# A GNN layer on one core: fifty node tiles finished inside the edge loop, and the residual of the others added in the tail by GpSimd

## Chip, cores and metric

One core of a Trainium2 chip runs the whole layer as one program. The metric is the device time of one execution in microseconds (us); lower is better. The profile is of one execution of the same program, with the span counted from its first to its last instruction.

## The reference

`x` is 12,500 nodes x 256 features, and there are 200,000 edges, sorted by destination, with 500 relation types. Cut to what matters:

```python
h = jnp.maximum(_layernorm(x, axis=-1), 0.0)
m = clifford_linear(h[src] * rel[edge_type], msg_w, msg_b)
m = m * gate[:, :, None]                      # a sigmoid per relation
norm = jnp.maximum(deg_src[src] * deg_dst[dst], 1.0) ** (-0.5)
h_agg = jax.ops.segment_sum(m * norm[:, None, None], dst, num_segments=num_nodes)
h_out = clifford_linear(h + h_agg, upd_w, upd_b)
return x + h_out.reshape(num_nodes, -1)
```

The destinations are `12500 * u**2` for uniform `u`, sorted, so low node numbers come early and get many edges. All arithmetic is float32 in value.

## The kernel before, in words

Nodes are held in 98 tiles of 128 (the last has 84 nodes). `acc`, in SBUF, has 98 tiles of 258 columns: 256 features, a bias weight and the in-degree. The kernel has three blocks, one after the other, with a barrier between them.

**Block 1, `prepare`.** It loads `x` into `acc`, counts source degrees with one-hot matmuls (VectorE builds the one-hots, 98 rounds), normalizes rows, and works through 49 pairs of tiles: TensorE turns and multiplies them with the update weights (`turn` L631, `multiply` L643), ScalarE copies the product to `base_row` (L424), GpSimd adds the residual `x_row` (`add_x`, L550), and SP stores the sum to `base_out` (L308), after loading the next `x_row` (L299). When the degrees are known (about 232 us), VectorE (L744) and ScalarE (L431) scale the 14 lots of seven tiles, and SP (L314) and ScalarE's queue (L435) store them to the table `h_tab`. SP's queue is in program order: each `store_lot` stands between `store_pair` and `load_row` of the pairs. GpSimd clears `acc` (L555) once lots are stored; VectorE derives the groups' tile numbers and a flag, L754 to L776. The flag picks the fast path of the loop, or a general one when a group of 768 edges spans more than 128 nodes.

**Block 2, `stage_4`, the edge loop.** 131 steps of 12 chunks of 128 edges, in four quarters `q` of three chunks. GpSimd issues 12 indirect gathers a step (`hrow`, L904), two steps ahead at most, since `hrow` has two buffers. For a quarter TensorE does 24 one-hot matmuls that pick the relation rows (`relate`, L1006) into `ps_rel[q % 2]`; VectorE multiplies by the gathered rows (L1091), ScalarE copies the high part (L942), VectorE subtracts it for the low part (L1095); TensorE sums both into nodes with 6 matmuls (`add`, L1025); every six chunks VectorE adds the sum into two tiles of `acc` (L1109). `relate` of quarter q waits for `low_ready` of quarter q-2. ScalarE also builds the one-hots of the relations (L949, L957). The loop body holds two steps, called a pair below.

**Block 3, `stage_5`, the tail.** For each of the 98 tiles: ScalarE copies the row (L1277), TensorE transposes it (L1291, two instructions), ScalarE copies it back (L1282), TensorE multiplies by `w_agg` (L1299, four instructions in the trace), VectorE adds the bias part (L1325) and the scaled product (L1329); SP loads `base_out` (L1244) and GpSimd's queue stores `out` (L1255, L1265), in lots of three or four tiles with buffers for 14 tiles. At its start SP first loads `w_agg` from DRAM (L1238), and ScalarE takes a square root (L1273).

Of the kernel before, what the change touches and what calls it, by code (L numbers as in the profile page):

```python
# [27 lines left out]
ds = bass.ds  # L28
# [23 lines left out]
def hold(eng, passed):  # L52


    eng.sem_inc(passed, 1)  # L55


class Sizes:


    def __init__(self, n, e, r):
# [15 lines left out]
        self.FLAT = self.NT * COUNT  # L77
        assert self.NT % 14 == 0 and self.NP <= 16000 and r <= 2048
        assert self.FLAT * P >= e and self.STEPS > 4 and 0 < self.FULL < P and self.KT > 1


def prepare(nc, z, io, dram, t):

    ctx = ExitStack()
    with ctx:
# [20 lines left out]
        EARLY = 4  # L106
        SECOND = 68
# [22 lines left out]
        bad = sb("bad", [P, 1], F32)  # L130

# [10 lines left out]
        w_agg = sb("w_agg", [P, 2, D], F32)  # L142
# [27 lines left out]
        ps_pair = ctx.enter_context(nc.psum_tensor("ps_iota", [P, 512], F32))  # L170
# [32 lines left out]
        bias_ready = sem("bias_ready")  # L203
        rel_zero = sem("rel_zeroed")
# [40 lines left out]
        with nc.Block() as block:  # L245
            @block.sync
            def _(sp):
# [44 lines left out]
                sp.wait_ge(w_ready, 2)  # L292
                sp.dma_start(dram["w_agg"].rearrange("h p d -> p h d"), w_agg[:, :, :]).then_inc(stored, 16)

                def load_row(pair):
                    s = pair % 2
                    at_least(sp, x_added, pair - 1)
                    if pair < PAIRS - 1:
                        sp.dma_start(x_row[:, s, :, :], io["x"][pair * (2 * P):(pair + 1) * (2 * P), :].rearrange(  # L299
                            "(t p) d -> p t d", p=P)).then_inc(x_row_in[s], 16)  # L300
                    else:
                        sp.dma_start(x_row[:, s, 0, :], io["x"][pair * (2 * P):pair * (2 * P) + P, :]).then_inc(x_row_in[s], 16)
                        sp.dma_start(x_row[0:z.LAST, s, 1, :], io["x"][z.NP - P:z.N, :]).then_inc(x_row_in[s], 16)
# [16 lines left out]
                for pair in range(PAIRS):  # L320
# [6 lines left out]
                    if pair + 2 < PAIRS:  # L327
                        load_row(pair + 2)
# [6 lines left out]
                sp.wait_ge(stored, 96)  # L335

            @block.scalar
            def _(act):
# [48 lines left out]
                nc.scalar.copy(t["w_ext"][:, :], ps_b[0:1, 0:D]).then_inc(w_ready, 1)  # L387
# [88 lines left out]
                for k in range(z.KT):  # L476
# [7 lines left out]
                              gated[0:z.RL, z.KT - 1, 0:z.DX]).then_inc(stored, 16)  # L484

            @block.gpsimd
            def _(pool):
                nc.gpsimd.memset(src_i[:, z.E % z.FLAT:z.FLAT], PAD_ID).then_inc(flat_set, 1)
                for n, pad in enumerate((0, PAD_ID, 0)):
# [13 lines left out]
                               allow_small_or_imprecise_dtypes=True).then_inc(iotas_set, 1)  # L503
                nc.gpsimd.iota(t["rel_id"][:, :], [[P, z.KT]], base=0, channel_multiplier=1,
# [41 lines left out]
                def add_x(pair):  # L546
                    s = pair % 2
                    pool.wait_ge(row_ready, pair + 1)
                    pool.wait_ge(x_row_in[s], 16 * (pair // 2 + 1) + (16 if pair == PAIRS - 1 else 0))
# [31 lines left out]
                for pair in range(20, PAIRS):  # L581
                    add_x(pair)
                    if pair == PAIRS - 3:
                        clear(0)
                clear(1)
                clear(2)

            @block.tensor
            def _(pe):
# [78 lines left out]
                for pair in range(PAIRS):  # L668
# [8 lines left out]
                    multiply(pair)  # L677
                pe.wait_ge(bad_ready, 1)
# [3 lines left out]
            def _(dve):  # L682
# [65 lines left out]
                digit = late[:, z.CH:z.CH + z.CH // 2].bitcast(I16)  # L748
# [5 lines left out]
                link(nc.vector.tensor_scalar(base, ps_first[:, 0:z.NG], float(z.NP - 1), 0.0, ALU.min, ALU.max))  # L754
# [17 lines left out]
                nc.vector.tensor_reduce(bad[:, :], far, AX.X, ALU.add).then_inc(bad_ready, 1)  # L772
# [6 lines left out]
def stage_4(nc, z, dram, t):  # L779

    ctx = ExitStack()
    with ctx:
# [23 lines left out]
        ps_window = ctx.enter_context(nc.psum_tensor("ps_window", [P, 512], F32))  # L806

        consts = sem("ends_set")
        zeroed = sem("acc_zeroed")
        iota_set = sem("iota_in_psum")  # L810
# [12 lines left out]
        added = [sem(f"added{g}") for g in range(2)]  # L823
# [18 lines left out]
        def over_steps(eng, step):  # L842

            for n in range(2):
                step(n, n, n // 2)
# [550 lines left out]
```

## Time and profile before

| What | us |
|---|---|
| median of 3 runs | 2377.84 (2377.54 to 2377.86) |
| the profiled execution, its own time | 2382.44 |
| its span | 2380.7 |
| block 1 | 0 to 292.9 |
| block 2, the edge loop | 292.9 to 2261.5 |
| block 3, the tail | 2261.8 to 2380.7 |
| busy: TensorE 2248.4, VectorE 2017.1, ScalarE 1882.1, GpSimd 1658.6 | share 94%, 85%, 79%, 70% |

The block borders are read from the timeline, where an engine's first instruction after a barrier starts. Busy shares are means over three blocks with different limits, so they don't say what any one block waits for; the windows and waits further down do. A matmul's listed duration is longer than the distance to the next one, as they overlap; counts in a window give the true pace.

### The profile page before, as it was taken

The page shows a single profiled execution, that of the slowest core. Times are in us where ns is not written, and L with a number is a line of the kernel's source. Part 1 is how long each engine was busy: PE and PEld are TensorE (multiplying, and loading weights), DVE is VectorE, ACT ScalarE, POOL GpSimd, SP SyncE. Part 2 cuts the span into 40 slices and gives each one's busy share as a digit, 9 for nine tenths or more (in the row PEclk, how much of TensorE's full clock was granted, in tenths as well). Part 3 has the DMA queues.
Part 4 walks back from the last instruction along what each step waited for, and adds up shares of the span by engine and source line. Part 5 has one row for each costly group of instructions (what it writes and reads, how often), then busy time and mean ns, then how long its engine had stood idle before and what let it go on. Part 6 is the DMA issues. An engine that isn't in the chain of part 4 may idle for free. (4 is left out here: it accounts for less than half of the span.)

```text
span 2380.7 us, 54340 instructions
## 1 busy us (share of the span) xinstructions
PE 2248.4 (94%) x18531; PEld 2183.2 (92%) x18531; DVE 2017.1 (85%) x2585; ACT 1882.1 (79%) x2526; POOL 1658.6 (70%) x1726
## 2 busy tenths in 40 slices
PE   5899299999999999999999999999999999999998
PEld 4789199999999999999999999999999999999987
DVE  8898588888888888888888888888888888888877
ACT  7776488888888888888888888888888888888765
POOL 6733477777777777777777777777777777777612
PEclk9999699999999999999999999999999999999999
DMA  9345955544455555445544554455544545555466
GB/s 309 99 145 152 277 132 132 131 132 131 132 131 132 132 131 132 131 131 131 131 131 132 131 132 131 132 131 132 131 130 130 132 131 132 131 132 131 110 222 214
DMA packets 257465, 341.15 MB, mean 143 GB/s; under 512 B 34325, under 2 KB 203891, under 8 KB 257423
## 3 DMA queue, kind: packets, MB, share of 16 engines
q0 software_dynamic: 78624, 218.57, 34.7%
q1 hardware_dynamic: 173215, 116.80, 16.9%
q10 hardware_dynamic: 5584, 5.24, 0.8%
q8 instruction: 25, 0.41, 0.1%
q14 instruction: 17, 0.14, 0.0%
HBM read 299.93 MB, written 40.55 MB: 143 GB/s over the span
## 5 line engine op out<-in xcount | busy, mean ns | idle before, releaser
L904 POOL DMA_INDIRECT hrow<-h_tab,idx x1563 | 1481.7, 948 | 482.4 <-issue 475.5
L1006 PE MATMUL ps_rel<-table,one 128*128 128x258 f32 x12504 | 1609.7, 285 | 57.6 <-ACT one L957 27.9
L1006 PEld LDWEIGHTS ps_rel<-table,one 128*128 128x128 f32 x12504 | 1544.3, 190 | 79.2 <-issue 75.3
L1091 DVE TENSOR_TENSOR ps_rel<-ps_rel,hrow 128x771 f32<-128x771 f32 x521 | 503.2, 966 | 244.9 <-DMA hrow<-h_tab,idx 158.2
L942 ACT CAST high<-ps_rel 128x771 fp32r<-128x771 f32 x521 | 419.3, 805 | 339.4 <-DVE ps_rel L1091 337.3
L949 ACT ACTIVATE one<-typ_b,rel_id 128x768 fp32r<-128x768 f16 x783 | 676.2, 930 | 2.9 <-DMA typ_b<-typ_row 2.9
L957 ACT ACTIVATE one<-one 128x2304 fp32r<-128x2304 f32 x261 | 556.7, 2133 | 0.0
L1095 DVE TENSOR_TENSOR low<-ps_rel,high 128x771 fp32r<-128x771 f32 x521 | 501.0, 962 | 29.9 <-ACT high L942 2.7
L1025 PE MATMUL ps_sum<-high,member 128*128 128x258 f32 x1563 | 397.9, 283 | 2.4 <-DVE acc L1109 2.4
L1025 PE MATMUL ps_sum<-low,member 128*128 128x258 f32 x1563 | 396.7, 282 | 0.0
L1025 PEld LDWEIGHTS ps_sum<-high,member 128*128 128x128 f32 x1563 | 297.0, 190 | 2.6 <-issue 2.6
L1025 PEld LDWEIGHTS ps_sum<-low,member 128*128 128x128 f32 x1563 | 295.0, 189 | 0.0
L1076 DVE TENSOR_SCALAR one<-typ_b,rel_id 128x768 fp32r<-128x768 f16 x261 | 261.9, 1003 | 3.8 <-DMA typ_b<-typ_row 3.8
L1082 DVE TENSOR_TENSOR member<-ps_window,place 128x768 fp32r<-128x768 f32 x261 | 247.2, 947 | 0.0
L1109 DVE SCALAR_TENSOR_TENSOR acc<-ps_sum,mask,acc 128x258 f32 x522 | 229.4, 481 | 4.2 <-PE ps_sum L1025 1.9
L550 POOL TENSOR_TENSOR work<-work 128x512 f32<-128x512 f32 x49 | 66.4, 1355 | 106.7 <-ACT work L424 88.4
L692 DVE TENSOR_TENSOR one_lo<-ps_iota,src_lo 128x2048 bf16<-128x2048 int16 x98 | 118.8, 1212 | 8.1 <-PE ps_deg L605 7.9
L605 PE MATMUL ps_deg<-one_hi,one_lo 128*128 128x98 bf16 x1568 | 91.3, 217 | 27.4 <-DVE one_hi L696 27.4
L605 PEld LDWEIGHTS ps_deg<-one_hi,one_lo 128*128 128x128 bf16 x1568 | 83.9, 102 | 32.7 <-DVE one_hi L696 31.6
L1299 PE MATMUL ps_final<-w_agg_back,a_tile 128*128 128x256 f32 x392 | 102.0, 384 | 0.0
L643 PE MATMUL turn<-upd_k,work 128*128 128x256 f32 x392 | 96.3, 390 | 0.0
L696 DVE TENSOR_TENSOR one_hi<-ps_iota,src_hi 128x1568 bf16<-128x1568 int16 x98 | 94.2, 961 | 0.0
(127 smaller groups left out, 917.4 us busy)
## 6 DMA issues: line engine op xcount, KB each, us to landing
typ_b<-typ_row SPq DMA_DIRECT2D x261, 192.0 KB
hrow<-h_tab,idx POOLq DMA_INDIRECT x1563
base_out<-work SPq DMA_DIRECT2D x49, 256.0 KB, 2.2
work<-in_x SPq DMA_DIRECT2D x48, 256.0 KB, 3.0
acc<-in_x SPq DMA_DIRECT2D x6, 1792.0 KB, 15.4
h_tab<-acc SPq DMA_DIRECT2D x10, 899.5 KB, 11.6
row<-base_out SPq DMA_DIRECT2D x14, 512.0 KB, 4.1
out<-done_row POOLq DMA_DIRECT2D x14, 512.0 KB, 4.8
```

Of the source, the lines that this page charges most:

```text
L605: mm = nc.tensor.matmul(ps_deg[:, 0:HI], one_lo[:, b, j, :, k], one_hi[:, b, j, :, k], start=False, stop=False)
L904: nc.gpsimd.indirect_dma_start(rows, None, dram[table], bass.IndirectOffsetOnAxis(ap=index, axis=0)).then_inc(landed, 16)
L942: nc.scalar.copy(high[:, places(q), 0:z.DX], ps_rel[q % 2][:, :, 0:z.DX]).then_inc(high_ready[q], 1)
L949: last = nc.scalar.activation(one[:, g, k, :].rearrange("p (r n) -> p r n", r=TRI), typ_b[:, g, :, 0:2 * P], ACT.Abs, bias=t["rel_id"][:, ...
L957: nc.scalar.activation(part, part.bitcast(F32), ACT.Relu, bias=1.0, scale=-1.0).then_inc(one_ready[g], 1)
L1006: mm = nc.tensor.matmul(ps_rel[q % 2][:, c, 0:z.DM], one[:, g, k, col:col + P], t["table"][:, k, a, :], start=(k == 0 and a == 0), stop=(k ...
L1025: mm = nc.tensor.matmul(ps_sum[:, 0:z.DM], member[:, odd, TRI * q + c, :], half[:, TRI * q + c, :], start=(q % 2 == 0 and c == 0 and a == ...
L1076: nc.vector.tensor_scalar(one[:, g, 0, :].rearrange("p (r n) -> p r n", r=TRI), typ_b[:, g, :, 0:2 * P], t["rel_id"][:, 0:1], None, ALU.is ...
L1082: nc.vector.tensor_tensor(member[:, odd, g * GRP:(g + 1) * GRP, :], ps_window[:, 0:WIN].rearrange("p (a w) -> p a w", a=1).to_broadcast((P ...
L1091: nc.vector.tensor_tensor(product, product, hrow[:, odd, places(q), :], ALU.mult).then_inc(msg_ready[q], 1)
L1095: nc.vector.tensor_tensor(low[:, places(q), 0:z.DX], ps_rel[q % 2][:, :, 0:z.DX], high[:, places(q), 0:z.DX].bitcast(F32), ALU.subtract).t ...
L1109: nc.vector.scalar_tensor_tensor(out=nodes, in0=ps_sum[:, 0:z.DM], scalar=t["mask"][:, n, ds(2 * i + g, 1)], in1=nodes, op0=ALU.mult, op1= ...
```

## The change

- Of the 98 node tiles, the first 50 (`FOLD`) are finished inside the edge loop, one per pair of steps, from pair `J0` = 14 to pair 63. The loop is cut into two: pairs 1 to 13 without this work and pairs 14 to 63 with it.
- For tile `c`, in the even step: ScalarE copies it out of `acc` (`stage_tile`) ahead of its first split; VectorE does three one-column instructions and `part_tile` (256 columns) at the ends of the quarters; TensorE does two transposes ahead of `relate` of quarter 2 (`turn_tile`); ScalarE copies them back (`copy_tile`) between its wait for the message and the high part of quarter 2, and takes a one-column square root (`root_tile`). In the odd step: TensorE does four products of 128 columns ahead of `relate` of quarter 0 (`multiply_tile`), and VectorE `finish_tile` ahead of the low part of quarter 0. They use free columns of `ps_rel[0]`. SP loads the tile's row of `base_out` and stores its row of `out` in the gaps between the loads of the types.
- Only tiles 0 to 49 get their residual in block 1 (`WITH_X` = 25 pairs); for the others `store_pair` waits for the product alone, and `x` isn't loaded.
- The tail has 48 tiles in four rounds of 12. SP loads `base_out` and `x` for every lot of four tiles, GpSimd adds them (`add_x`) and also issues the stores, in one program order; VectorE waits for that sum. `w_agg` and the bias row stay on the chip between blocks; an early square root at the end of block 1 leaves its table loaded.
- The flag also counts groups whose first node lies in a tile that is finished earlier.

```diff
+        self.HALF = (self.STEPS - 2) // 2
+        self.FOLD = 50
+        self.J0 = self.HALF - self.FOLD
...
+        WITH_X = z.FOLD // 2
...
-                sp.wait_ge(w_ready, 2)
-                sp.dma_start(dram["w_agg"].rearrange("h p d -> p h d"), w_agg[:, :, :]).then_inc(stored, 16)
...
-                    sp.wait_ge(x_added, pair + 1)
+                    if pair < WITH_X:
+                        sp.wait_ge(x_added, pair + 1)
+                    else:
+                        sp.wait_ge(row_ready, pair + 1)
...
-                    if pair + 2 < PAIRS:
+                    if pair + 2 < WITH_X:
                         load_row(pair + 2)
...
+                nc.scalar.activation(logit[:, 0:1], t["eps"][:, :], ACT.Sqrt)
...
-                for pair in range(20, PAIRS):
+                for pair in range(20, WITH_X):
                     add_x(pair)
-                    if pair == PAIRS - 3:
-                        clear(0)
-                clear(1)
-                clear(2)
+                for n in range(3):
+                    clear(n)
...
+        ps_tile = ps_rel[0][:, 0:2, z.DM:z.DM + P]
...
+                    with sp.Fori(z.J0 + 1, z.HALF) as j:
+                        loads(2 * j)
+                        store_tile(j - z.J0 - 1)
+                        loads(2 * j + 1)
+                        load_row(j - z.J0)
...
+                def stage_tile(c):
+                    at_least(act, tile_product, c)
+                    nc.scalar.copy(a_tile[:, :, :].rearrange("p a l -> p (a l)"), node_tile(c)).then_inc(tile_staged, 1)
...
+                        if c is not None and not odd:
+                            for half in range(2):
+                                act.wait_ge(added[half], 2 * i - 2)
+                            stage_tile(c)
                         split(i, 0)
...
+                def multiply_tile(c):
+                    pe.wait_ge(tile_copied, c + 1)
+                    for f in range(2):
+                        for a in range(2):
+                            mm = nc.tensor.matmul(ps_tile[:, f, :], a_tile[:, a, :], t["w_agg"][:, a, f * P:f * P + P], start=(a == 0), stop=(a == 1))
+                    mm.then_inc(tile_product, 1)
...
+                        if c is not None and q == 2:
+                            turn_tile(c)
+                        if c is not None and q == 0:
+                            multiply_tile(c)
...
+                def finish_tile(c):
+                    dve.wait_ge(tile_product, c + 1)
+                    dve.wait_ge(tile_chain, 4 * c + 4)
+                    node = node_tile(c).rearrange("p (a l) -> p a l", a=2)
+                    nc.vector.scalar_tensor_tensor(out=node, in0=ps_tile, scalar=tile_norm[:, 1:2], in1=node,
+                                                   op0=ALU.mult, op1=ALU.add).then_inc(tile_done, 1)
...
-        TILES = 14
-        TURN_BUFS = 7
-        LOTS = [(0, 4), (4, 7), (7, 11), (11, TILES)]
+        TILES = 12
+        TURN_BUFS = 6
+        LOTS = [(0, 4), (4, 8), (8, TILES)]
...
+                def add_x(i, n):
+                    s0, s1 = LOTS[n]
+                    pool.wait_ge(row_in[n], 32 * (i + 1) + (16 if i == L and s1 == TILES else 0))
+                    nc.gpsimd.tensor_tensor(row[:, s0:s1, :], row[:, s0:s1, :], x_row[:, s0:s1, :], ALU.add).then_inc(x_added, 1)
...
+                for n in range(len(LOTS)):
+                    add_x(0, n)
+                for i in range(L + 1):
+                    for n in range(len(LOTS)):
+                        store(i, n)
+                        if n and i < L:
+                            add_x(i + 1, n - 1)
+                    if i < L:
+                        add_x(i + 1, len(LOTS) - 1)
```

## Rows read from the trace of the kernel before

**Rows 1.** The page's chain that ended last, by line, shares of the span.
```profile
PE ps_final L1299 4%; PE ps_a_turn L1291 1%; ACT L1273 0%; ACT a_row L1277 0%; DVE done_row L1329 0%; POOL out L1255 0%; POOL out L1265 0%; DVE row L1325 0%; ACT in_norm L1273 0%; DVEq L1328 0%; POOLq L55 0%
```

**Rows 2.** Windows of the edge loop: early part, then the rest.
```profile
core 0: us, PE busy (x) PEld busy (x) DVE busy (x) ACT busy (x) POOL busy (x), PEclk, DMA share, GB/s
330.00:360.00 30.00, 30.00 (x250) 29.99 (x250) 26.29 (x33) 25.48 (x30) 22.70 (x24) 1.00 0.50 133
360.00:480.00 120.00, 119.86 (x989) 119.45 (x988) 105.78 (x133) 102.29 (x115) 90.74 (x97) 1.00 0.51 133
700.00:2220.00 1520.00, 1490.55 (x12142) 1472.33 (x12140) 1303.52 (x1618) 1256.12 (x1417) 1150.29 (x1214) 1.00 0.50 131
```

**Rows 3.** Groups between 700 and 2220 us: count, busy, mean ns, idle before.
```profile
L904 POOL DMA_INDIRECT hrow<-h_tab,idx x1214 | 1150.7, 948 | 370.0 <-issue 370.0
...
L1091 DVE TENSOR_TENSOR ps_rel<-ps_rel,hrow 128x771 f32<-128x771 f32 x405 | 391.2, 966 | 194.1 <-DMA hrow<-h_tab,idx 139.4 <-PE ps_rel L1006 52.4
L1095 DVE TENSOR_TENSOR low<-ps_rel,high 128x771 fp32r<-128x771 f32 x404 | 388.5, 962 | 20.7
L942 ACT CAST high<-ps_rel 128x771 fp32r<-128x771 f32 x405 | 325.9, 805 | 263.9 <-DVE ps_rel L1091 262.1 <-issue 0.2
```

**Rows 4.** Window of the tail's steady part; columns as in rows 2.
```profile
2272.00:2368.00 96.00, 95.98 (x527) 81.86 (x527) 77.36 (x176) 59.98 (x176) 19.07 (x25) 1.00 0.68 235
```

**Rows 5.** The chain in order of time: products six tiles apart.
```profile
2357.60 0.87 PE ps_final L1299 x4
2364.11 0.87 PE ps_final L1299 x4
```

**Rows 6.** Groups of the tail's instructions, whole span.
```profile
L1299 PE MATMUL ps_final<-w_agg_back,a_tile 128*128 128x256 f32 x392 | 102.0, 384 | 0.0
...
L1329 DVE SCALAR_TENSOR_TENSOR done_row<-ps_final,in_norm,row 128x256 f32<-128x256 f32 x98 | 47.4, 484 | 21.5 <-DVE row L1325 11.9 <-PE ps_final L1299 9.1
L1325 DVE SCALAR_TENSOR_TENSOR row<-w_ext_rows,b_norm,row 128x256 f32<-128x256 f32 x98 | 46.7, 476 | 2.3 <-DMA row<-base_out 1.6 <-issue 0.8
...
L1277 ACT COPY a_row<-acc 128x256 f32 (+1 forms) x98 | 39.7, 408 | 0.6
```

**Rows 7.** The timeline where the tail starts and where it ends.
```profile
2261.81 1.28 ACT L1273 ACT_TABLE_LOAD   x1 [4.84 <-PEq L868]
...
2266.42 0.48 DVE L1325 SCALAR_TENSOR_TENSOR row<-w_ext_rows,b_norm,row 128x256 f32<-128x256 f32 x1 [1.59 <-DMA row<-base_out]
...
2268.26 0.48 DVE L1329 SCALAR_TENSOR_TENSOR done_row<-ps_final,in_norm,row 128x256 f32<-128x256 f32 x1 [1.36 <-PE ps_final L1299]
...
2375.36 0.57 POOL L1265 DMA_DIRECT2D out<-done_row  x1
```

**Rows 8.** DMA issues by line: count, KB, median us to landing.
```profile
row<-base_out SPq DMA_DIRECT2D x14, 512.0 KB, 4.1
...
out<-done_row POOLq DMA_DIRECT2D x13, 384.0 KB, 4.1
```

**Rows 9.** DMA rate in 40 slices of 2262 to 2300 us.
```profile
GB/s 10 239 235 379 377 361 349 257 0 0 0 0 36 88 268 427 390 408 315 9 51 313 426 351 259 384 162 13 12 85 382 444 327 410 268 13 17 123 383 430
```

**Rows 10.** Single lines' durations, min/median/max: GpSimd's elementwise instructions.
```profile
L550 POOL TENSOR_TENSOR work<-work x49: 1272/1281/2816, 82.0 to 276.6; 128x512 f32<-128x512 f32 x49
...
L577 POOL TENSOR_TENSOR rel_all<-rel_all,gate_w x1: 2369/2369/2369, 151.7 to 151.7; 128x1024 f32<-128x1024 f32 x1
```

**Rows 11.** Window of the end of the first block; columns as in rows 2.
```profile
235.00:292.00 57.00, 16.76 (x70) 12.61 (x68) 37.71 (x81) 25.89 (x61) 27.89 (x9) 0.65 1.00 292
```

**Rows 12.** Waits in 230 to 295 us.
```profile
POOL work L550 <- DMA work<-in_x: 18.3, 2, 12.4
...
ACT work L424 <- DMA base_out<-work: 16.9, 4, 7.6
```

**Rows 13.** The timeline of SP's queue, then VectorE, around that block's end.
```profile
279.88 2.14 SPq L314 DMA_DIRECT2D h_tab<-acc  x2
...
292.97 0.07 DVE L1061 MEMSET high<- 128x12 f32 x1 [11.65 <-PEq L245]
```

More of the change, by code:

```diff
@@ L677, in _ @@
                     multiply(pair)
+                pe.wait_ge(deg_ready, 1)
+                nc.tensor.matmul(ps_pair[:, P:P + D], ones[0:1, :], w_ext[:, :], start=True, stop=True).then_inc(w_rows_ready, 1)
                 pe.wait_ge(bad_ready, 1)
@@ L747, in _ @@
                 far = late[:, 0:z.CH]
[L748 removed]
+                early = late[:, z.CH:z.CH + z.NG]
+                digit = late[:, z.CH + z.NG:z.CH + z.NG + z.CH // 2].bitcast(I16)
                 wide = late_hi[:, 0:z.CH]
@@ L823, in stage_4 @@
         added = [sem(f"added{g}") for g in range(2)]
+        tile_staged, tile_turned, tile_copied, tile_product, tile_chain, tile_done = (
+            sem(f"tile_{n}") for n in ("staged", "turned", "copied", "product", "vector_chain", "done"))
+        tile_root, tile_row_in, tile_out = (sem(f"tile_{n}") for n in ("in_deg_root", "row_in", "stored"))
         passed = [sem(f"passed_{n}") for n in ("pool", "sp", "dve")]
@@ L907, in fast, with step @@
                 def fast():
-                    def step(i, odd, before):
+                    def step(i, odd, before, c):
                         for q in range(live(i)):
@@ L967, in step @@
                             indices(i + 2, 0)
+                        if c is not None and not odd:
+                            root_tile(c)
                         if exists(i + 1):
@@ L1029, in add, with step @@
                         mm.then_inc(summed[q], 1)
-                    def step(i, odd, before):
+                    def step(i, odd, before, c):
                         first = isinstance(i, int) and i == 0
@@ L1173, in general, with stage_5 @@
                         group(g)
+                    with dve.Fori(0, z.FOLD) as c:
+                        clamp_tile(c)
+                        inverse_tile(c)
+                        bias_tile(c)
+                        part_tile(c)
+                        finish_tile(c)
                 fast_or_general(dve, fast, general)
-def stage_5(nc, z, dram, t, out):
+def stage_5(nc, z, io, dram, t, out):
     ctx = ExitStack()
@@ L1237, in _ @@
             def _(sp):
[L1238 removed]
                 def step(i):
                     for n, (s0, s1) in enumerate(LOTS):
+                        node = i * (TILES * P) + (z.FOLD + s0) * P
                         at_least(sp, row_done, (i - 1) * TILES + s1)
[L1243 to L1244 removed]
+                        sp.dma_start(row[:, s0:s1, :], dram["base_out"][node:node + (s1 - s0) * P, :].rearrange(
                             "(t p) d -> p t d", p=P)).then_inc(row_in[n], 16)
[L1246 to L1247 removed]
+                        if i == L and s1 == TILES:
+                            sp.dma_start(x_row[0:z.LAST, TILES - 1, :], io["x"][z.NP - P:z.N, :]).then_inc(row_in[n], 16)
+                            s1 -= 1
+                        sp.dma_start(x_row[:, s0:s1, :], io["x"][node:node + (s1 - s0) * P, :].rearrange(
+                            "(t p) d -> p t d", p=P)).then_inc(row_in[n], 16)
+                for i in range(L + 1):
                     step(i)
@@ L1301, in multiply @@
                     mm.then_inc(product, 1)
-                pe.wait_ge(ones_set, 1)
-                nc.tensor.matmul(ps_w[:, 0:D], one_row[:, :], t["w_ext"][:, :], start=True, stop=True).then_inc(w_ext_ps, 1)
-                pe.wait_ge(w_in, 16)
                 over_tiles(pe, multiply, turn, AHEAD)
@@ L1358, in gnn_layer @@
         sb(keep, "table", [P, z.KT, 2, z.DM], F32R)
-        sb(keep, "w_ext", [1, D], F32)
+        sb(keep, "w_agg", [P, 2, D], F32)
         sb(keep, "tile_id", [1, z.NG], I32)
```

246 lines of the change are left out of this document (157 added, 89 removed).

## The prediction

> **What bounds the kernel now.** I read the chain that ended last first. It covers only the tail, and TensorE's product heads it [rows 1]. So the tail is TensorE's, and its price per tile is a distance on that chain: two products six tiles apart stand 6.51 us apart, 1.085 us a tile [rows 5]; in the steady part TensorE is busy 95.98 of 96 us [rows 4]. VectorE's two instructions take 484 + 476 ns of that [rows 6].
>
> For the loop the chain says nothing, so I read windows of it. Early, 330 to 480 us, TensorE issues 250 + 989 matmuls in 150 us, that is 8.26 a us; a step has 120 of them, so 14.53 us at most, and in the fullest window, 250 in 30 us, 14.40. From 700 to 2220 us it is 12142 in 1520 us, 7.99 a us, 15.02 us a step [rows 2]. GpSimd does 1214 gathers in those 1520 us: 1.252 us each, twelve make 15.02 [rows 2, 3]. It never waits for anybody: its idle time, 370 us over 1214 gathers, 0.30 each, is all its own issue, while VectorE waits 139.4 us for gathered rows and 52.4 for TensorE [rows 3]. So GpSimd's gathers set the loop, and TensorE, though 98% busy by its modelled durations, has 15.02 - 14.45 = 0.57 us of room in a step (14.45 is my middle of 14.40 and 14.53), 1.15 in a pair.
>
> The first block I read at its end, where the DMA share is 1.00 over 57 us at 292 GB/s and TensorE is busy only 16.76 us [rows 11]. GpSimd waits up to 12.4 us for an `x_row` and ScalarE up to 7.6 for a `base_out` store, which are queued behind stores of `h_tab` [rows 12]. The last two lots leave SP at 279.9 and the next block starts at 292.97 [rows 13]. That end is a matter of bytes and of SP's order.
>
> **Tail, fewer tiles.** 50 tiles x 1.085 = **-54.2 us** [rows 5]. TensorE is the limit throughout, so all of it is on the path.
>
> **Tail, its start.** Before, the table load ran from 2261.8, VectorE had its first rows at 2266.4 and the first finished tile started at 2268.3 [rows 7]. Now the table load and the `w_agg` load are gone, which lets TensorE begin earlier, but VectorE must wait for a sum. A load of 512 KB lands 4.1 us after issue [rows 8]; `x` is the second load, with 512 KB more in front, 1.4 us at 380 GB/s [rows 9], so it lands near 2261.9 + 4.1 + 1.4 = 2267.4. GpSimd adds 1024 columns in 2.37 us [rows 10]. VectorE starts at 2269.9, 3.5 later than before, and finishes tile 0 at 2271; TensorE, two products ahead, stops meanwhile. VectorE needs 0.96 a tile and catches up a little, TensorE may restart at a lower clock. I take +3 (bounds +1 and +5).
>
> **Tail, its steady part.** Per lot of four tiles (4.34 us) GpSimd has one add of 2.37 us [rows 10] and one store issue, 0.57 for the small one at the end [rows 7], 0.8 allowed here: it fits. The loop of buffers is the finer question: a lot's loads leave when its rows of the round before are done, eight tiles or 8.68 us ahead of need. Two loads, 1 MB, need 4.1 + 1.4 = 5.5 us, then 2.4 for the add, 7.9, plus the wait behind a store issue in GpSimd's order, 0.8: 8.7, just the time there is. The third add of a round also stands ahead of the first store of the next round, which leaves some 4 us late. Bytes: 3 x 128 KB in 1.085 us are 362 GB/s, against 235 now at a share of 0.68 [rows 4], which would scale to 1.05 of the engines; but single slices reach 380 to 444 GB/s [rows 9]. I take **+2** (0 when all is hidden; +12, one us a lot, if bytes or the buffers limit).
>
> **Tail, its end.** The last lot now has three tiles left to store after the last tile's 84 KB, so 384 KB (4.1 us to landing [rows 8]) begin 0.8 us after the last row where they began before it. The last store was issued at 2375.4 for an end at 2380.7 [rows 7]. **+0.5** (0 to +2). Tail in sum: -54.2 + 3 + 2 + 0.5 = **-48.7**.
>
> **Loop, TensorE.** A tile's work is the tail's two transposes and the same products, cut into twice as many instructions of half the columns. The lower bound is the tail's price, 1.085. An upper one: an instruction of 128 columns costs as much as one of 256. The chain's four take 0.87 [rows 5], so eight take 1.74 instead, and the tile 1.96. In between lies the pitch of the relation matmuls, 14.45 / 120 = 0.12 us: ten instructions, 1.20. The halved ones have half the columns to stream, so I stay near the lower end, 1.15. A pair then takes TensorE 28.90 + 1.15 = 30.05 us, and GpSimd 30.04. The room is used up, but not exceeded. `hrow` is two steps deep, so TensorE can be late within a pair without GpSimd stopping.
>
> **Loop, the other engines.** VectorE gets `part_tile` and `finish_tile`, priced at 476 and 484 ns [rows 6], and three one-column instructions, I estimate 0.15 each: 1.4 us a pair on top of 1303.5 / 1520 x 30.04 = 25.8 [rows 2]. ScalarE gets two copies of at most 408 [rows 6] and a root, estimated 0.25: 1.07 on top of 1256.1 / 1520 x 30.04 = 24.8 [rows 2]. Neither becomes the limit. Where they stand matters more: `copy_tile` makes the high part of quarter 2 0.37 us later and `finish_tile` the low part 0.48, and `relate` two quarters on waits for it. A quarter is 14.45 / 4 = 3.61 us of TensorE, and the chain of product, high part and low part is 0.966 + 0.805 + 0.962 = 2.7 [rows 3]; the buffer is wanted 4.3 us after its `relate` ended (two sums of 6 x 0.12 and one `relate` of 24 x 0.12), so there is 1.6 us less the gaps. VectorE's own order eats part of it. I take bubbles of 0.05 a pair; with the 0.01 above, 50 pairs give **+3** (0 to +40, the latter at 1.96 a tile).
>
> SP's new loads and stores, 100 of 128 KB in 1500 us, are 13 MB, some 9 GB/s beside 131. They are costed at nothing: SP has them in the gaps, and the row is wanted three quarters after it is asked for. If that cover is gone, VectorE waits in `part_tile` and with it the low part of the next quarter. The drawn destinations let the fast path stand: tile c is closed at pair c + 14, when the sorted edges have gone at least 220 nodes past its end, worked out from the inputs.
>
> **First block.** From 235 us on, five pairs' `x` loads go (counted in SP's timeline; 4.8 of 256 KB), 1.27 MB of 57 x 292 = 16.6: 4.3 us at that rate [rows 11]. The adds go from GpSimd's order, so `clear` isn't ahead of a sum that SP waits for, and the last lots leave SP earlier than 279.9. But the same 12.9 MB of `h_tab` (98 x 128 rows of 1028 bytes) must pass. Earlier in the block VectorE's one-hots are the limit and the saved adds cost nothing there. I take **-5** (-9 if the queues stay full, -1 if only order changes). `w_agg`'s store, the longer flag and the early table load (1.28 us [rows 7]) lie beside the `h_tab` stores, which end some 10 us after VectorE's chain.
>
> **Sum.** -48.7 + 3 - 5 = -50.7 us. The profiled execution took 2382.44 with a span of 2380.7; it becomes 2331.7. The median of the runs is 4.6 lower than the profiled one, so 2377.84 - 50.7 = **2327**.
>
> **A rule against the tail.** Beside VectorE's one-hots GpSimd's 512-column add takes 1281 ns; its longest, at the end of the block, is 2816 [rows 10]. If that factor of 2.2 holds in the tail, an add of 1024 columns takes 5.2 us and a lot 6.0 instead of 4.34: 12 x 1.7 = 20 us more, 2347. VectorE's tail instructions read PSUM and one buffer each now (`w_ext` was in SBUF), as the one-hots do, so I expect 2.4. The Trainium skill (GPSIMD Engine Reference, Specifications) says that GpSimd shares its SBUF interfaces with VectorE, with contention when VectorE has two SBUF inputs or a 2-port mode; by that rule the new `bias` instruction no longer collides, and the old form would.
>
> **A rule on the tables.** The loop's pairs now hold a square root beside absolute value and ReLU. A table load takes 1.28 us [rows 7]; two in each pair would be 2.57 x 50 = 128 us of ScalarE, on 24.8 + 1.07 of 30.04 a pair, which it could hold barely, with late high parts. The Trainium skill (ScalarE: Activation LUTs, Table sets) says that cheap functions such as abs and relu are in every set, so by it none is loaded.
>
> **Rivals.** (a) *TensorE takes the loop.* Its price near 1.5 to 1.9, or bubbles of the same size, in place of 1.15: +0.4 to +0.8 a pair, +20 to +40 us, 2344 to 2364. For it: the room is 1.15 and I spend all of it. Chance 0.17. (b) *The tail is held by its loads or by GpSimd's adds*: +10 to +20, 2335 to 2347. Chance 0.15. (c) *Slower.* The tile's copies and `finish_tile` stand in the one chain that every quarter passes. If TensorE stops behind them in both steps, for more than 53.7 / 50 = 1.07 us a pair above what the room takes, the gain of the other two blocks is gone; at 1.5 us the time is 2377.84 - 53.7 + 75 = 2399. Against it: the 1.6 us worked out above. Chance 0.05. (d) *Nothing is gained in the first block*: +5, 2332, within the likeliest case's range. (e) Table loads in the loop: 2377.84 - 53.7 + 50 x 1.3 = 2389 if half of each pair's two loads is seen. Chance 0.01.
>
> **How the numbers follow.** The likeliest, 0.62, is GpSimd's pace in the loop and TensorE's in the tail; its range is 2317 to 2336. (a) and (b) reach up to 2364; the range that leaves out 2 in 10 is 2316 to 2348. Within 0.2% (4.8 us, what a measurement of this kernel can tell) lies next to nothing: 0.01; (c) and (e) give slower, 0.06 in all with what I haven't thought of; faster 0.93.
>
> **What would show it.** Gathers 1.252 us apart, back to back, in the second loop, and 15.02 us a step: right; GpSimd waiting for messages there: (a) or (c). TensorE's products in the tail 1.085 apart and 48 of them; VectorE's bias instruction waiting for GpSimd's add more than at the start: (b). The second block starting near 288. Ten TensorE instructions of a tile within 1.1 to 1.2 us. What makes the prediction wrong is a stop of TensorE in the pairs with a tile.

## The result, and the profile after

| What | before | changed |
|---|---|---|
| median, us | 2377.85 (2377.54 to 2378.36) | 2357.82 (2354.15 to 2363.06, 4 runs) |
| ratio, 95% interval | | 0.9917 (0.9897 to 0.9938) |
| span of the profiled execution | 2380.7 | 2361.2 |
| block 1 | 294.0 | 293.9 |
| block 2, the edge loop | 1967.8 | 1990.6 |
| block 3, the tail | 118.9 | 76.7 |

Here and below a block begins at SP's first load in it (`typ_b`, or the first one of the tail). The change gains 20 us; the forecast was 51, range 2316 to 2348, so the measured time lies outside it, on the slow side: faster, as forecast, but by less than half. By parts of the profiled executions:

| Part | forecast | measured |
|---|---|---|
| block 1 | -5 | -0.1 |
| edge loop | +3 | +22.8 |
| tail | -48.7 | -42.2 |
| sum | -50.7 | -19.5 |

The loop first. Windows of it after the change; they answer to rows 2:

```profile
core 0: us, PE busy (x) PEld busy (x) DVE busy (x) ACT busy (x) POOL busy (x), PEclk, DMA share, GB/s
...
360.00:480.00 120.00, 120.00 (x994) 119.99 (x993) 105.38 (x133) 102.17 (x116) 90.78 (x96) 1.00 0.51 133
700.00:2220.00 1520.00, 1513.29 (x12438) 1500.84 (x12437) 1332.96 (x1839) 1269.10 (x1543) 1142.54 (x1209) 1.00 0.52 139
```

A pair has 250 TensorE instructions now, so 12438 in 1520 us are 49.75 pairs of 30.55 us. GpSimd's 1209 gathers are 50.4 pairs, so within this window it gets 0.6 of a pair, some 1.25 steps, further ahead of TensorE. Groups and waits between 700 and 2220 us, against rows 3:

```profile
L954 POOL DMA_INDIRECT hrow<-h_tab,idx x1209 | 1143.1, 946 | 377.7 <-issue 355.4 <-ACT idx L996 22.3
...
L1217 DVE TENSOR_TENSOR ps_rel<-ps_rel,hrow 128x771 f32<-128x771 f32 x398 | 384.8, 967 | 138.1 <-PE ps_rel L1103 134.1 <-DMA hrow<-h_tab,idx 2.9
L1223 DVE TENSOR_TENSOR low<-ps_rel,high 128x771 fp32r<-128x771 f32 x399 | 382.8, 959 | 31.1 <-ACT high L1006 20.5
L1006 ACT CAST high<-ps_rel 128x771 fp32r<-128x771 f32 x399 | 321.3, 805 | 228.7 <-DVE ps_rel L1217 228.6
```

VectorE's wait for gathered rows fell from 139.4 to 2.9 us and its wait for TensorE rose from 52.4 to 134.1 [rows 3]. GpSimd, which before waited for nobody, now waits 22.3 us for indices. The bound has passed from GpSimd to TensorE. Its timeline in one pair shows what a tile costs (start, modelled duration):

```profile
1000.47 0.38 PE L1076 MATMUL ps_rel<-ident,a_tile_in_loop 128*128 128x128 f32 x2
1000.61 3.14 PE L1103 MATMUL ps_rel<-table,one 128*128 128x258 f32 x24
1003.59 0.29 PE L1122 MATMUL ps_sum<-high,member 128*128 128x258 f32 x1
...
1007.81 0.28 PE L1122 MATMUL ps_sum<-low,member 128*128 128x258 f32 x1
1008.20 1.13 PE L1083 MATMUL ps_rel<-w_agg,a_tile_in_loop 128*128 128x128 f32 x8
1009.08 3.15 PE L1103 MATMUL ps_rel<-table,one 128*128 128x258 f32 x24
1012.07 0.28 PE L1122 MATMUL ps_sum<-high,member 128*128 128x258 f32 x1
```

Starts are what counts. The two transposes take 0.14, the eight products 0.88 (1008.20 to 1009.08), and the `relate` behind each of them 2.98 and 2.99. In a step without a tile the first `relate` takes 2.94 to 2.97 and the other three 2.90. Two such starts, one pair apart, in the first loop of the same kernel:

```profile
361.41 3.12 PE L1103 MATMUL ps_rel<-table,one 128*128 128x258 f32 x24
...
390.45 3.12 PE L1103 MATMUL ps_rel<-table,one 128*128 128x258 f32 x24
```

So a pair without a tile takes TensorE 29.04 us where it doesn't stand still. Back in the pair with a tile: between the last `add`, at 1007.81 with a pitch of 0.12, and the first product at 1008.20 there is a stop of 0.27. ScalarE's timeline says why:

```profile
1004.99 0.37 ACT L986 COPY a_tile_in_loop<-ps_rel 128x256 f32<-128x256 f32 x1 [0.44 <-DVE ps_rel L1217]
1005.26 0.81 ACT L1006 CAST high<-ps_rel 128x771 fp32r<-128x771 f32 x1
1005.95 2.14 ACT L1021 ACTIVATE one<-one 128x2304 fp32r<-128x2304 f32 x1
```

The tile's copy stands ahead of the high part and of the one-hots; these end at 1008.09, and `relate` of the next quarter 0 (with the products at its head) waits for them. Before, in an early step, they ended at 442.14 and that `relate` began at 442.31:

```profile
440.01 2.13 ACT L957 ACTIVATE one<-one 128x2304 fp32r<-128x2304 f32 x1
...
442.31 1.97 PE L1006 MATMUL ps_rel<-table,one 128*128 128x258 f32 x15
```

That is 0.17 of room, for a copy of 0.37. In the steps between 360 and 480 us this distance is 0.09 to 0.32, and in those with 0.10 or less TensorE already stands still before that `relate`, mostly for 0.03 to 0.04: the room was nearly used up before the change.

The tail. SP's loads, GpSimd's first add and VectorE's first bias instruction, in the order of their starts (compare rows 7):

```profile
2284.47 0.37 SPq L1382 DMA_DIRECT2D row<-base_out  x1
2284.89 0.51 SPq L1387 DMA_DIRECT2D x_row<-in_x  x1
...
2291.18 2.33 POOL L1397 TENSOR_TENSOR row<-row,x_row 128x1024 f32<-128x1024 f32 x1 [32.54 <-DMA x_row<-in_x]
...
2293.62 0.48 DVE L1471 SCALAR_TENSOR_TENSOR row<-ps_kept,b_norm,row 128x256 f32<-128x256 f32 x1 [7.49 <-POOL row L1397]
```

VectorE starts 9.15 us into the block where it started 4.6 into it before [rows 7]. Later the chain in order of time shows two more stops, behind the pieces that begin at 2307.93 and 2341.52:

```profile
2307.93 0.37 SPq L1382
2308.34 8.88 DMA x_row<-in_x
2317.29 2.31 POOL row L1397
2319.59 6.88 DMA out<-done_row
2326.62 0.50 DVE row L1471
...
2329.25 1.52 PE ps_final L1451 x4
...
2341.52 0.53 SPq L1385
2342.10 7.18 DMA x_row<-in_x
2349.34 2.36 POOL row L1397
```

A reload of a lot is on the chain: 8.9 us to land, 2.3 for the sum, then a store that GpSimd could issue only behind that sum, and whose buffer VectorE wants again. The DMA issues by line, against rows 8 (count, KB, median us to landing):

```profile
row<-base_out SPq DMA_DIRECT2D x12, 512.0 KB, 4.8
x_row<-in_x SPq DMA_DIRECT2D x11, 512.0 KB, 6.6
out<-done_row POOLq DMA_DIRECT2D x11, 512.0 KB, 6.9
```

And block 1's end, the window of rows 11:

```profile
235.00:292.00 57.00, 20.34 (x89) 15.45 (x88) 36.24 (x89) 30.53 (x68) 16.85 (x3) 0.70 1.00 272
```

The bytes fell from 292 to 272 GB/s, 1.1 MB less, but the DMA share is 1.00 as before and VectorE begins block 2 at 292.84 instead of 292.97.

### The profile page after: what moved, and what is told of

Read it like the earlier page. It is cut to its first block and busy times, and to the rows that moved or that the text cites. A ratio compares the mean times of both kernels' runs of the same rounds, so it can differ in the third digit from the quotient of the medians.

```text
span 2361.2 us, 55364 instructions
## 1 busy us (share of the span) xinstructions
PE 2247.7 (95%) x18731; PEld 2194.0 (93%) x18731; DVE 2021.3 (86%) x2734; ACT 1880.0 (80%) x2577; POOL 1639.3 (69%) x1699
## 5 line engine op out<-in xcount | busy, mean ns | idle before, releaser
L1208 DVE TENSOR_TENSOR member<-ps_kept,place 128x768 fp32r<-128x768 f32 x261 | 247.2, 947 | 0.0
L700 DVE TENSOR_TENSOR one_lo<-ps_kept,src_lo 128x2048 bf16<-128x2048 int16 x98 | 118.7, 1211 | 7.7 <-PE ps_deg L611 7.7
L704 DVE TENSOR_TENSOR one_hi<-ps_kept,src_hi 128x1568 bf16<-128x1568 int16 x98 | 94.0, 959 | 0.0
L563 POOL MEMSET acc<- 128x9030 f32 (+2 forms) x3 | 16.9, 5617 | 97.8 <-DMA h_tab<-acc 97.8
L649 PEld LDWEIGHTS turn<-upd_k,work 128*128 128x128 f32 x392 | 72.4, 195 | 8.9
## 6 DMA issues: line engine op xcount, KB each, us to landing
h_tab<-acc SPq DMA_DIRECT2D x10, 899.5 KB, 15.5
```

Of the source, the lines that this page charges most:

```text
L1208: nc.vector.tensor_tensor(member[:, odd, g * GRP:(g + 1) * GRP, :], ps_window[:, 0:WIN].rearrange("p (a w) -> p a w", a=1).to_broadcast((P ...
```

## The experiments

The first four ran on one chip (the kernel before takes 2382.66 there), the next four on a second (2380.0), the last four on a third (2378.13). Each was timed in 3 rounds. Lengths of blocks are from the profiled executions.

**The fold alone, residual in block 1 for all tiles.**

```diff
-        WITH_X = z.FOLD // 2
+        WITH_X = z.NT // 2
-                for n in range(len(LOTS)):
-                    add_x(0, n)
```

> The fold alone: fifty tiles finished in the loop as in the changed kernel, but the residual of all 98 tiles is read and added in the first block as before, and the tail loads base_out alone. Theory (the loads of x and their sum hold the tail: in the changed kernel its 48 tiles take 76.7 us, where 48 tiles at 1.084 us and the 12.6 us of start and end of before would make 64.7): the tail falls to 65 to 67 us, the first block stays at 292.9 since leaving the loads out saved nothing there, the loop stays 23 us longer than before; 2346 to 2349 us. Rival (the tail is long for its fewer tiles and shorter buffers, not for x): 2357 us. Rival (the first block did gain from the lighter traffic): it starts the loop some us later than 292.9.

Measured 2354.22, ratio 0.9878 (0.9861 to 0.9894). Tail 62.4 us, so the residual costs the changed kernel 14.3 us there. Loop 1990.7, as in the changed kernel. The time is 5 us above the 2346 to 2349 expected, since block 2 started at 298.8 and not at 292.9: the second rival. In ratios to the kernel before this kernel is 6 to 9 us faster than the changed one, and not the 14.3 of its tail, so block 1 gives back some 5 to 8 us.

**The residual alone: two tiles finished in the loop instead of 50**, and `x` added for these two alone in block 1.

```diff
-        self.FOLD = 50
+        self.FOLD = 2
```

> The residual alone, as far as the tiling lets it: FOLD is 2 instead of 50, so 96 tiles pass the tail in eight rounds of 12, with x loaded and added there by GpSimd; almost none is added in the first block. Theory (each lot's loads land too late for GpSimd's order, some 3 us a round): the loop is as before, 292.9 to 2262, the tail is 8 x 3 = 24 us longer than before less two tiles, 2378 + 24 - 2 = 2400 us. Rival (only the start and the end of the tail cost): 2378 + 4 = 2382 us. Rival (the first block gains 5 us, as forecast): the loop starts near 288.

Measured 2400.93, ratio 1.0068 (1.0049 to 1.0086): slower than before. The loop takes 1964.3 and the tail 136.8 us for 96 tiles, where before it took 118.9 for 98. At 1.085 a tile that is 20 us for the residual, near the 24 expected. Block 1, nearly without `x`, is no shorter (298.1).

**The loop without its tile work; the output of the first 50 tiles is left out.**

```diff
-                    step(2 * j + n, n, j, j - z.J0)
+                    step(2 * j + n, n, j, None)
```

> The changed kernel without any work on the fifty tiles in the loop (no copies, transposes, products, roots, loads or stores of them; the first fifty tiles of the output are left out). Theory (the whole 23 us of the longer loop are this work): gathers 1.252 us apart throughout, 30.04 us a pair instead of 30.54, the tail starts near 2262; 2358 - 23 = 2335 us. Rival (the loop is also longer because it is cut in two or because its code is larger): it stays above 2340 us.

Measured 2338.41, ratio 0.9823 (0.9801 to 0.9844). Loop 1963.2, and 12161 TensorE instructions in 1520 us: GpSimd's pace [rows 2]. So all of the loop's loss is the tile work, not the other code of the changed loop. (The edit takes out SP's loads and stores of the tiles too, so it doesn't part them from the rest of that work.)

**The tile's PSUM space moved to the odd quarters.**

```diff
-        ps_tile = ps_rel[0][:, 0:2, z.DM:z.DM + P]
+        ps_tile = ps_rel[1][:, 0:2, z.DM:z.DM + P]
```

(with the transposes, copy and products one quarter later)

> The tile's work moved one quarter: its free columns are in ps_rel[1] instead of ps_rel[0], so the transposes stand ahead of relate of quarter 1 of the even step, the copy back in the split of quarter 1, the products ahead of relate of quarter 1 of the odd step and the end ahead of the low part there. Theory (TensorE stops 0.27 us a pair ahead of the products because ScalarE's copy stands ahead of the one-hots that the same relate waits for; behind quarter 1 ScalarE builds distances, which are wanted later): the stop goes, 30.54 becomes 30.25 us a pair, 2358 - 13 = 2345 us. Rival (VectorE's odd quarters, which hold the node sum and the first one-hot, are full, and the 0.48 us of finish_tile make the low part late there): 2358 us or more.

Measured 2402.28, ratio 1.0083 (1.0066 to 1.01). A pair takes 31.31 us, and the loop 2029.1. The theory missed and its rival holds: the same instructions cost 0.8 us a pair more here. TensorE now stands still ahead of `relate` of quarter 0 in both steps, for 0.39 and 0.46 us in the pair looked at. Both stops end with ScalarE's one-hots, as the stop in the changed kernel did:

```profile
1011.93 2.12 ACT L1021 ACTIVATE one<-one 128x2304 fp32r<-128x2304 f32 x1
...
1014.16 3.14 PE L1103 MATMUL ps_rel<-table,one 128*128 128x258 f32 x24 [0.22 <-issue]
```

The high part ahead of these one-hots had waited for VectorE's product, and VectorE came to that product straight from other work. That fits the rival, VectorE's full quarters, though which of the moved instructions made them late wasn't tried.

**The changed kernel again**, the control for the next three.

> The changed kernel itself, as the measure for the others on this chip. Expected: 0.99 of the kernel before; a pair of steps with a tile takes 30.54 us; the second block starts between 291 and 297 us, which is the spread of that start so far among kernels whose first block is the same.

Measured 2357.42, ratio 0.9903 (0.9886 to 0.9919); loop 1990.4, pair 30.55, tail 78.8. Block 2 started at 289.5, below the 291 to 297 expected.

**The tile's copy on VectorE instead of ScalarE**, ahead of the bias part.

```diff
-                        if c is not None:
-                            copy_tile(c)
                         nc.scalar.copy(high
...
                                 elif q == 2:
+                                    copy_tile(c)
                                     bias_tile(c)
```

> The changed kernel with the copy of the transposes back to SBUF taken from ScalarE and given to VectorE, behind the low part of quarter 2 of the even step. Theory (TensorE's stop of 0.27 us ahead of the products is ScalarE's copy, which stands ahead of the one-hots that the same relate waits for): the stop goes or falls under 0.1, 30.54 becomes 30.3 us a pair, 10 to 13 us faster than the changed kernel. Rival (the stop is VectorE's or the price of the products alone): the stop stays and VectorE's 0.48 us more make it longer, 0 to 20 us slower.

Measured 2339.36, ratio 0.9827 (0.9811 to 0.9844), 18 us below the control, where 10 to 13 were expected. Its window, and the stretch around the products:

```profile
700.00:2220.00 1520.00, 1519.31 (x12587) 1516.18 (x12586) 1366.22 (x1912) 1269.87 (x1512) 1149.58 (x1216) 1.00 0.53 140
```

```profile
1000.49 0.28 PE L1114 MATMUL ps_sum<-low,member 128*128 128x258 f32 x1
1000.61 1.06 PE L1075 MATMUL ps_rel<-w_agg,a_tile_in_loop 128*128 128x128 f32 x8
1001.42 3.15 PE L1095 MATMUL ps_rel<-table,one 128*128 128x258 f32 x24
```

The products begin 0.12 behind the last `add`: no stop. The pair takes 30.19 (12587 instructions are 50.35 pairs). With 29.04 for a pair without a tile, the tile costs 1.15: transposes 0.19, products 0.81, and most of the rest a longer pitch of the relation matmuls right behind them. TensorE is now busy 1519.31 of 1520, and still slower than GpSimd's 30.04.

**Half of the products; half of the columns of the first 50 tiles are left out.**

```diff
-                    for f in range(2):
+                    for f in range(1):
                         for a in range(2):
                             mm = nc.tensor.matmul(ps_tile[:, f, :], a_tile
```

> The changed kernel with two of the four products of a tile left out in the loop (four TensorE instructions instead of eight; half the columns of the first fifty tiles are left out of the output). Theory (in a pair with a tile TensorE sets the pace, so its work counts in full): 0.44 us less a pair, 30.54 becomes 30.10, near the 30.04 of the gathers; 20 to 22 us faster than the changed kernel. Rival (another engine's chain sets the pace and the products fill a wait): under 5 us.

Measured 2333.46, ratio 0.9816 (0.9799 to 0.9832), 24 us below the control, pair 30.08: back at GpSimd's pace, while the stop ahead of the products is still there (0.26 in the pair looked at). Two ways to take some 0.4 us of TensorE's time from a pair give back 18 and 24 us, most or all of the loop's loss, as they must if the loop is TensorE's by that little.

**Both: the fold alone, and the copy on VectorE.**

> The fold with the residual kept in the first block (as e1_fold_only, which was 8 to 9 us better than the changed kernel against the kernel before) and the copy on VectorE (as e6). Theory (the two are in different blocks and add up): 0.9880 - 0.005 = 0.983 of the kernel before, 20 us faster than the changed kernel. Rival (the copy on VectorE hinders): 0.988 or more.

Measured 2329.83 (2328.39 to 2332.31), ratio 0.9788 (0.9772 to 0.9805). It is the best version: 28 us below the changed kernel (20 were expected, with 10 to 13 from the copy where 18 came), 50 below the one before. Loop 1972.1, tail 62.5; block 1 is 6 us longer than in the control. Against the copy on VectorE alone the tail is 16.1 us shorter (62.5 against 78.6), the time 9.5.

**The tail with loads of `x` of 1 KB; the last 48 tiles get no `x`.**

```diff
-                        sp.dma_start(x_row[:, s0:s1, :], io["x"][node:node + (s1 - s0) * P, :].rearrange(
-                            "(t p) d -> p t d", p=P)).then_inc(row_in[n], 16)
+                        sp.dma_start(x_row[0:1, s0, :], io["x"][node:node + 1, :]).then_inc(row_in[n], 16)
```

(GpSimd adds `row` to itself)

> The changed kernel with the tail's loads of x shrunk to one row of 1 KB each and GpSimd adding the rows to themselves, so that number, order, waits and duration of the adds stay and the bytes go; the output of the last 48 tiles lacks x. The tail of the changed kernel takes 76.7 us and that of the one with the fold alone 62.4. Theory A (the loads set the tail: a pair of loads lands 6.2 to 8.9 us after issue, and the reload of a buffer is on the chain): landing falls to about 4 us, first bias instruction some 7 us after the block's start instead of 9.15, tail 65 to 69 us, total 8 to 12 us below the changed kernel. Theory B (GpSimd's adds of 2.35 us and their order with the stores set it): landing falls but the tail stays at 72 us or more, total at most 4 us lower.

Measured 2345.18, ratio 0.9857 (0.9841 to 0.9874). Tail 63.6 us, below even theory A's 65 to 69. GpSimd's first adds:

```profile
2288.36 5.59 POOL L1395 TENSOR_TENSOR row<-row 128x1024 f32<-128x1024 f32 x3 [29.89 <-DMA x_row<-in_x]
...
2299.72 1.91 POOL L1395 TENSOR_TENSOR row<-row 128x1024 f32<-128x1024 f32 x1
```

The first starts 4.7 us into the block, where it started 6.7 into it, and VectorE waits for it only at the start. An add took 1.91 instead of 2.35. Its inputs are one buffer here and there are fewer bytes under way, and no run parts the two; so this run takes 0.44 an add from the sums along with the bytes.

**The tail with all loads, and adds of 4 columns of each tile; the last 48 tiles lack the rest of `x`.**

```diff
-nc.gpsimd.tensor_tensor(row[:, s0:s1, :], row[:, s0:s1, :], x_row[:, s0:s1, :], ALU.add)
+nc.gpsimd.tensor_tensor(row[:, s0:s1, 0:4], row[:, s0:s1, 0:4], x_row[:, s0:s1, 0:4], ALU.add)
```

> The changed kernel with all loads of x in the tail as they are, but GpSimd adds 4 of the 256 columns of each tile; the output of the last 48 tiles lacks the rest of x. Theory A (loads): each add's 2.35 us leave the chain once at the start and once in each of the two later stops, so the tail goes from 76.7 to 70 to 72 us and the waits for x_row stay 6 to 9 us after issue. Theory B (adds): tail 63 to 66 us, and the stop of VectorE behind a late store is gone.

Measured 2344.76, ratio 0.9861 (0.9845 to 0.9878). Tail 65.2 us, not theory A's 70 to 72. Theory A holds for the experiment above and theory B for this one, so neither holds alone: it is the sum of landing and add that is too long for the room of 8.68 us. The changed kernel's median landing and add are 6.6 + 2.35 = 8.95, its late ones 8.9 + 2.3 = 11.2; here it is 6.4 + 0.2, and with small loads about 4.7 + 1.9, by the tail's first add. Either cut brings it under.

**Block 1 with 24 of the 49 `base_out` stores cut to 1 KB; the tail reads rows of `x` instead.**

```diff
+                    if pair < z.FOLD // 2:
...
+                        sp.dma_start(dram["base_out"][pair * (2 * P):pair * (2 * P) + 1, :],
+                                     base_row[0:1, s, 0, :]).then_inc(row_out[s], 16)
```

> The changed kernel with the base_out stores of the pairs from 25 on shrunk to one row of 1 KB in the first block (the tail reads rows of x in their place, same bytes, so the output of the last 48 tiles is wrong). 24 stores of 256 KB go from the stretch whose DMA share is 1.00, four times what the five x loads had there. Theory A (what fills the queues at the end of the first block is the h_tab stores alone, so other bytes beside them are nearly free): the second block starts within 3 us of the changed kernel's on this chip, total the same within 3. Theory B (bytes at 292 GB/s, as the prediction had it; 24 stores of which some 20 lie in the stretch are 5.2 MB, 18 us): the second block starts 10 us or more earlier, total 10 to 18 us lower.

Measured 2354.01, ratio 0.9896 (0.988 to 0.9913), against the changed kernel's 0.9903 on the second chip. Block 2 starts at 285.4. On this chip two executions with the changed kernel's own first block had it at 286.7 and 292.0 (the two experiments above), so the gain in these executions is 1 to 7 us, and theory B's 10 to 18 is ruled out.

**The kernel before, profiled beside them.**

> The kernel before, profiled on the same chip as the three others, whose first blocks (except the third's) are the changed kernel's: the start of the second block here against theirs is what the x loads and adds of the first block are worth. Theory A (loads beside the h_tab stores are nearly free): within 2 us of the others. Theory B (the prediction's 5 us): 4 to 6 us later than theirs. Time within 0.2% of the kernel before.

Measured 2379.06, ratio 1.0006 (0.9996 to 1.0015). Block 2 starts at 295.5, the tail takes 119.2. That is 3.5 and 8.8 us later than in the two executions with the changed first block, so theory A's 2 us is out and theory B's 4 to 6 lies between the two. The loop takes 1964.6 here, 3.2 less than in the first profile of this kernel. Over all profiled executions the start of block 2 was:

| `x` added in block 1 for | start of block 2, us |
|---|---|
| all 49 pairs | 294.0, 295.5, 295.8, 298.8 |
| 25 pairs | 286.7, 289.5, 289.5, 289.9, 292.0, 292.3, 293.9, 297.0 |
| 1 pair | 298.1 |

The same instructions spread over 10 us. The means of the first two lines differ by 4.7 us. On each of the three chips the executions with all 49 pairs start block 2 later than every one with 25: 298.8 against 292.3 and 297.0, 295.8 against 289.5 to 289.9, 295.5 against 286.7 and 292.0. The medians of the timed runs say the same where two kernels differ in this and in the tail alone. With the copy on VectorE, adding the residual of all tiles in block 1 shortens the tail by 16.1 us and the loop by 0.6, but the time only by 9.5, which leaves 7 for block 1; the same comparison without the copy leaves 5 to 8. The last line, a single execution, speaks against it. So 5 us or somewhat more for the 24 pairs' `x` is likely; it isn't shown beyond doubt.

## Why the prediction was wrong, point by point

**Direction, and the tail's tiles.** Right. 50 tiles x 1.085 = 54.2 us: with the fold alone the tail went from 118.9 to 62.4 and 62.5, which is 56.4. Where the 2.2 beyond it come from wasn't shown; the table load and the `w_agg` load that left the tail's start may be part of it.

**The loop, +3: this term failed**, and with it the forecast; +22.8 was measured. Two pieces of it:

- *A pair's own TensorE time, 28.90.* It is 29.04. The tile's 1.15 came out as forecast. The 14.45 a step was the middle of 14.53, from 150 us of windows [rows 2], and 14.40, from one window of 30 us, in which a single instruction more or less shifts the result by 0.06; 14.53 was right, and the middle took 0.14 off a pair. The real room was 1.00 a pair and not 1.15: 29.04 + 1.15 = 30.19 instead of 30.05, over GpSimd's 30.04. 50 x 0.15 is some 7 us; the loop with the copy on VectorE is 4.9 to 8.1 us longer than those of the kernel before (1972.7 against 1967.8 and 1964.6).
- *"Bubbles of 0.05 a pair".* They were 30.55 - 30.19 = 0.36, 18 us, and one move shows whose: the copy taken off ScalarE gives 18 us. I costed the copy for the high part just behind it, and worked out 1.6 us of room for that chain. I didn't look one instruction further: the one-hots stand behind the high part in ScalarE's order, the `relate` two quarters on waits for them, and their room was 0.17 us in the step looked at. The second place for the tile's work shows the same: there too the stops end with the one-hots. The rival "TensorE takes the loop" had the sign, the place and the size (2344 to 2364) with a chance of 0.17; its condition, a tile near 1.5 to 1.9 with bubbles counted in, is what happened: 1.15 + 0.36 = 1.51, and 0.14 more in the pair's own time.

So the step that failed is "the room is used up, but not exceeded". It rested on two sums that agree to 0.01 us a pair, while TensorE's was known to 0.13 a step, by the two windows. What the runs showed is a loop at TensorE's pace, 30.55 a pair.

**The tail's residual, +3, +2 and +0.5.** The mechanism was right and the sizes too small. The tail is 76.7 (78.8 and 78.6 in two other kernels with the same tail), where 118.9 - 54.2 + 5.5 = 70.2 was forecast. VectorE's start came 9.15 us into the block, forecast 8.1: the second load landed 6.21 us after its issue and not 5.1. The steady part has two long stops; "8.7, just the time there is" was the sum that decided, and I took +2 beside a bound of +12. Landing was 6.6 in the median and up to 8.9, the sum 8.95 to 11.2 against 8.68. A stop costs more than its length, since TensorE's clock falls:

```profile
2294.00:2304.00 10.00, 9.16 (x41) 7.57 (x42) 7.11 (x17) 4.06 (x12) 5.65 (x4) 0.83 0.42 132
...
2324.00:2334.00 10.00, 7.73 (x34) 6.12 (x33) 5.01 (x12) 3.66 (x11) 4.78 (x3) 0.83 0.77 256
```

In both stretches, after TensorE had stood still for VectorE, the granted clock is 0.83 in the mean, and a tile's products take up to 1.71 us in the first and 1.69 in the second instead of 0.87, twice as long, which is the 1.2 GHz level of the clock instead of 2.4. At "TensorE may restart at a lower clock" I had left this inside +3.

**GpSimd's adds.** 2.33 to 2.38 us, all twelve, as taken; the 5.2 of the rule against the tail didn't come. The Trainium skill (GPSIMD Engine Reference, Specifications) puts contention where VectorE has two SBUF inputs or a 2-port mode; with one from PSUM there was none, and the trace agrees as far as it goes: no add here ran beside a VectorE instruction with two SBUF inputs.

**Block 1, -5.** In the two executions compared it is -0.1, over all of them -4.7 in the mean with a spread of 10, and the timed runs agree with some -5. So the number is likely right, but by luck as far as its working goes. Bytes at 292 GB/s is refuted: 24 stores less bring at most 7 us where their bytes would be 18. So stores beside those of `h_tab` cost little there. What then shortens the block, whether the loads or the adds in GpSimd's order, stays open. That `h_tab`'s own stores end the block was only argued: a lot's store from SP lands 15.5 us after issue in the changed kernel (median) and 11.6 before, so the queues held them longer though others had left.

**Table loads.** The tail's, of 1.28 us, is now at the end of block 1 (L490), and there is none in the loop, as the Trainium skill (ScalarE: Activation LUTs, Table sets) has it for cheap functions; the rival was rightly small.

**The sum.** In the two profiled executions 19.8 us are missed in the loop, 6.5 in the tail and 4.9 in block 1: 31 of a forecast of 50.7. The last is within the scatter of block 1.

## What to carry to other kernels

When an instruction is put into an engine's order, cost the delay for every instruction behind it up to the next idle time of that engine, each with the room of its own reader. Here the neighbour was worked out at 1.6 us of room, and the one behind it had 0.17. Take an engine's pace from the longest undisturbed stretch, or from starts one period apart: the count in a window of 30 us was 0.13 us a step off. When two engines are forecast within 0.01 of each other, the forecast is that either may bind, and the range must hold both. And a buffer that is reloaded just in time has a latency in its sum: take the late landings, not the median, and ask which queue stands behind the wait.

## What the runs showed of the hardware

- The 24 relation matmuls right behind the tile's f32 transposes took 2.98 to 2.99 us instead of 2.90, in each of three kernels. Behind the products they took the same, at a place where they take 2.94 to 2.97 without a tile. What costs it wasn't tried.
- A GpSimd add of 1024 columns took 1.91 us with one buffer as both inputs and small loads beside it, and 2.35 with two buffers and full loads.
- Two loads of 512 KB issued 0.4 us apart in an idle moment: the second landed 6.2 us after its issue; a single one before landed in 4.1 [rows 8].
- 24 stores of 256 KB taken from a stretch with a DMA share of 1.00 moved its end by 1 to 7 us.
- Identical first blocks ended 10 us apart on three chips, and 5.3 apart on one.
